# Expert layer: fp32 products replaced by three products of rounded and residual parts, with the experts unrolled

**Profile.** One profiled execution on the slowest core, in us unless ns is written; L12 is line 12 of the kernel. 1 busy time (PEld: TensorE's weight loads), 2 busy tenths in 40 slices (PEclk: granted clock), 3 DMA queues, 4 the chain that ended last, 5 costly groups with the idle time before them and its releaser, 6 DMA issues. The chain is left out here.

```text
span 1779.3 us, 21192 instructions
## 1 busy us (share of the span) xinstructions
PE 1456.7 (82%) x6565; PEld 874.7 (49%) x6565; DVE 923.0 (52%) x1756; ACT 543.3 (31%) x1011; POOL 678.2 (38%) x955
## 2 busy tenths in 40 slices
PE   7999999999999776999699876668679983199950
PEld 4565555555555663445466532224434543077740
DVE  4665665566554557454440379983765534011125
ACT  3444544444454321434322230004313331022100
POOL 4778777878778324000100114552510002500024
PEclk9999999999999888999899888779889985599985
DMA  3321212121213235520000000000423102334313
GB/s 94 83 78 39 64 42 49 42 60 48 47 44 101 83 76 70 134 38 2 1 0 0 1 1 0 0 0 1 111 36 56 20 1 66 113 108 131 97 62 109
DMA packets 73604, 93.81 MB, mean 53 GB/s; under 512 B 15025, under 2 KB 50882, under 8 KB 73154
## 3 DMA queue, kind: packets, MB, share of 16 engines
q1 hardware_dynamic: 70034, 84.30, 19.1%
q0 software_dynamic: 3072, 8.39, 1.5%
q10 hardware_dynamic: 432, 0.26, 0.0%
HBM read 46.00 MB, written 16.91 MB: 35 GB/s over the span
## 5 line engine op out<-in xcount | busy, mean ns | idle before, releaser
L710 ACT ACTIVATE x_tok<-mla_banks 128x512 f32<-128x512 f32 (+3 forms) x384 | 168.4, 489 | 297.3 <-PE mla_banks L603 290.7
L485 POOL TENSOR_TENSOR mla_sums_by_key<-mla_sums_by_key,x_tok 128x512 f32<-128x512 f32 (+3 forms) x256 | 225.2, 901 | 25.2 <-POOL x_tok L462 11.7
L183 POOL TENSOR_TENSOR ln_rstd<-ln_var_eps,minus_half 128x16 f32<-128x16 f32 x6 | 17.5, 2920 | 523.9 <-DVE ln_var_eps L174 523.9
L619 PE MATMUL mla_banks<-x_tok,mla_v_tok 128*64 128x512 f32 (+3 forms) x768 | 145.7, 500 | 23.9 <-POOL x_tok L462 22.7
L783 DVE TENSOR_REDUCE mla_part_max<-mla_banks 128x1 f32<-128x512 f32 (+3 forms) x256 | 132.5, 578 | 59.9 <-PE mla_banks L545 33.9
L602 PE MATMUL mla_banks<-mla_q_split,mla_k_high 128*128 128x512 f32 (+3 forms) x384 | 147.0, 391 | 0.9 <-DMA mla_q_and_shift<-mla_shift_rows 0.7
L1296 ACT ACTIVATE x_scratch<-x_banks 128x512 f32<-128x512 f32 x160 | 90.7, 600 | 136.0 <-PE x_banks L1222 101.6
L603 PE MATMUL mla_banks<-mla_q_and_shift,mla_k_low_and_one 128*128 128x512 f32 (+3 forms) x384 | 130.0, 347 | 0.0
L1357 DVE TENSOR_REDUCE x_neg_max<-x_banks 128x2 f32<-128x308 f32 x256 | 107.3, 471 | 39.4 <-PE x_banks L1189 38.7
L1691 PE MATMUL gla_acc<-gla_q_state,gla_collect 128*128 128x512 f32 x128 | 83.7, 788 | 48.4 <-POOL gla_q_state L1767 48.2
L1767 POOL TENSOR_TENSOR gla_q_state<-gla_state,gla_q_chan 128x1024 f32<-128x1024 f32 x32 | 77.1, 2410 | 112.3 <-DVE gla_state L1888 112.3
(11 more groups left out here) (264 smaller groups left out, 2979.6 us busy)
## 6 DMA issues: line engine op xcount, KB each, us to landing
mla_k_high<-mla_k_high SPq DMA_DIRECT2D x64, 128.0 KB, 2.3
mla_q_and_shift<-mla_q_split SPq DMA_DIRECT2D x64, 128.0 KB, 2.3
mla_inv_sum<-mla_inverse_sums SPq DMA_DIRECT2D x32, 256.0 KB, 3.9
x_q_stack<-x_chan_high SPq DMA_DIRECT2D x64, 128.0 KB
moe_w<-in_moe_w SPq DMA_DIRECT2D x16, 512.0 KB, 6.1
rows_by_expert<-zeros SPq DMA_DIRECT2D x10, 512.0 KB, 4.1
moe_x_expert<-rows_by_expert SPq DMA_DIRECT2D x8, 640.0 KB, 5.0
results_by_expert<-moe_y_expert SPq DMA_DIRECT2D x8, 640.0 KB, 4.0
```

The source lines that it names most:

```text
L485: nc.gpsimd.tensor_tensor(so_far, before, pT[:, slot + h, 0:n], ALU.add).then_inc(add_done, 1)
L619: done = nc.tensor.matmul(outp[HEAD[h], BANK - n:], v[:, half * SEQ_TILES + j, h, :], pT[:, slot + h, 0:n], start=(j == 0), stop=(j == QT ...
L710: nc.scalar.activation(pT[:, c % PR, 0:n], ring_t[:, c % TR, 0:n], ACT.Exp).then_inc(exp_done, 1)
```

**Starting point.**

| what | value |
|---|---|
| median of three runs | 1781.27 us |
| profiled execution, its own time | 1781.06 us |
| its span | 1779.3 us |
| busy over the span | PE 1456.7 us (82%), DVE 923.0 us, ACT 543.3 us, POOL 678.2 us |
| up products, L2054, x256 | 71.9 us busy |
| down products, L2066, x320 | 71.2 us busy |
| copies of transposed tokens, DVE L2198, x32 | 15.0 us, 487 ns mean |
| granted clock from 1530 to 1550 us, PE busy 0.00 us | 0.50 |
| granted clock from 1550 to 1570 us, PE busy 17.17 us | 0.80 |
| granted clock in each 20 us from 1570 to 1710 us | 1.00 |

**Reference program.**

```python
E = 8; K = 2; CF = 1.25; D = 256; F = 512
cap = ceil(CF * T * K / E)                     # 640 rows for each expert
probs = softmax(xf @ router_w + router_b)
topk_p, topk_i = top_k(probs, K)               # then normalised to sum 1
...
buf = buf[:-1].reshape(E, cap, d)              # tokens sorted by expert
h = gelu(einsum('ecd,edf->ecf', buf, w1) + b1[:, None, :], approximate=False)
eo = einsum('ecf,efd->ecd', h, w2) + b2[:, None, :]
...
out = zeros_like(xf).at[st].add(eo_flat[slot] * w)
```

**Patch.** Tokens, weights and the hidden values are each split into a high part, rounded to fp32r, and a low part, the rest rounded to fp32r; each fp32 product becomes three fp32r products (high by high and the two mixed ones). ScalarE rounds weights and hidden values, VectorE subtracts; VectorE does both steps for the tokens. The loop over experts is unrolled on every engine. The order on TensorE becomes up, transposes of the next expert, down. ScalarE rounds the next expert's w1 and w2 after the first and second part of this one's GELUs, and VectorE subtracts them after the hidden values of that part. The hidden tile becomes single, and b2 of all experts is loaded once.

```diff
--- before.py
+++ after.py
@@ -1955,10 +1955,13 @@
         to_row = sb("to_row", [P, K, TILES], I32)
         from_row = sb("from_row", [P, K, TILES], I32)
         xe = sb("x_expert", [P, PER, CT, D])
-        xeT = sb("x_expert_chan", [P, PER, KT, CAP])
+        xe_high, xe_low = (sb("x_expert_" + n, [P, PER, KT, CAP], F32R) for n in ("high", "low"))
         w1, w2 = sb("w1", [P, PER, KT, F]), sb("w2", [P, PER, FT, D])
-        b1, b2 = sb("b1", [P, PER, FT]), sb("b2", [P, PER, D])
-        hidden = sb("hidden", [P, PER, FT, CAP])
+        w1_high, w1_low = (sb("w1_" + n, [P, PER, KT, F], F32R) for n in ("high", "low"))
+        w2_high, w2_low = (sb("w2_" + n, [P, PER, FT, D], F32R) for n in ("high", "low"))
+        b1, b2 = sb("b1", [P, PER, FT]), sb("b2", [P, E, D])
+        hidden = sb("hidden", [P, FT, CAP])
+        h_high, h_low = (sb("hidden_" + n, [P, FT, CAP], F32R) for n in ("high", "low"))
         ye = sb("y_expert", [P, PER, CT, D])
         got = sb("gathered", [P, GR, K, D])
         route = st.enter_context(nc.psum_tensor("moe_route", [P, BANK], F32))
@@ -1971,10 +1974,13 @@
                              "rank_done", "rows_ready"))
         x_loaded = [sem(f"x_loaded{m}") for m in range(PER)]
         w_loaded = [sem(f"w_loaded{m}") for m in range(PER)]
+        b2_loaded = sem("b2_loaded")
         stored = [sem(f"stored{m}") for m in range(PER)]
-        scattered, tp_done, tp_copied, up_done, gelu_done, dn_done, dn_copied = (
-            sem(n) for n in ("scattered", "tp_done", "tp_copied", "up_done", "gelu_done",
+        scattered, tp_done, tp_split, up_done, gelu_done, dn_done, dn_copied = (
+            sem(n) for n in ("scattered", "tp_done", "tp_split", "up_done", "gelu_done",
                              "dn_done", "dn_copied"))
+        w_rounded, w_split, h_rounded, h_split = (
+            sem(n) for n in ("w_rounded", "w_split", "hidden_rounded", "hidden_split"))
         gathered = [sem(f"gathered{n}") for n in range(GR)]
         summed = sem("summed")
         block = st.enter_context(nc.Block())
@@ -1989,27 +1995,27 @@
                 sp.dma_start(w1[:, m, :, :], d["moe_w1"][e].rearrange("(k p) n -> p k n", p=P)).then_inc(w_loaded[m], 16)
                 sp.dma_start(w2[:, m, :, :], d["moe_w2"][e].rearrange("(k p) n -> p k n", p=P)).then_inc(w_loaded[m], 16)
                 sp.dma_start(b1[:, m, :], d["moe_b1_cols"][e]).then_inc(w_loaded[m], 16)
-                sp.dma_start(b2[:, m, :], d["moe_b2"][e].rearrange("(o n) -> o n", o=1).to_broadcast([P, D])).then_inc(w_loaded[m], 16)
 
             for m in range(PER):
                 load_weights(m, m)
+            for e in range(E):
+                sp.dma_start(b2[:, e, :], d["moe_b2"][e].rearrange("(o n) -> o n", o=1).to_broadcast([P, D])).then_inc(b2_loaded, 16)
             sp.wait_ge(scattered, 16 * K * TILES)
             for m in range(PER):
                 sp.dma_start(xe[:, m, :, :], rows[m]).then_inc(x_loaded[m], 16)
 
...
+            for e in range(E):
+                m = e % PER
+                if e + PER < E:
+                    sp.wait_ge(tp_done, (e + 1) * TPS)
+                    sp.dma_start(xe[:, m, :, :], rows[e + PER]).then_inc(x_loaded[m], 16)
+                    sp.wait_ge(w_split, 2 * (e + 1))
+                    sp.wait_ge(gelu_done, (e + 1) * UPS)
+                    sp.dma_start(w1[:, m, :, :], d["moe_w1"][e + PER].rearrange("(k p) n -> p k n", p=P)).then_inc(w_loaded[m], 16)
+                    sp.dma_start(w2[:, m, :, :], d["moe_w2"][e + PER].rearrange("(k p) n -> p k n", p=P)).then_inc(w_loaded[m], 16)
+                    sp.dma_start(b1[:, m, :], d["moe_b1_cols"][e + PER]).then_inc(w_loaded[m], 16)
+                sp.wait_ge(dn_copied, (e + 1) * CT)
+                sp.dma_start(results[e], ye[:, m, :, :]).then_inc(stored[m], 16)
 
         @block.tensor
         def _(pe):
@@ -2025,70 +2031,82 @@
             nc.tensor.matmul(route[:, N:2 * N], before[:, :], ch, start=True, stop=True)
             nc.tensor.matmul(route[:, 2 * N:3 * N], ones[:, :], ch, start=True, stop=True).then_inc(rank_done, 1)
 
...
+            def transposes(e):
+                m = e % PER
+                pe.wait_ge(x_loaded[m], 16 * (e // PER) + 16)
+                for n, (lo, hi, k) in enumerate((lo, hi, k) for lo, hi in PARTS for k in range(KT)):
+                    wait(pe, tp_split, e * TPS + n - 1)
+                    for t in range(lo, hi):
+                        last = nc.tensor.transpose(tp[:, n % 2, (t - lo) * P:(t - lo + 1) * P],
+                                                   xe[:, m, t, k * P:(k + 1) * P], core.ident[:, :])
+                    last.then_inc(tp_done, 1)
+
+            def up_part(e, q):
+                m, (lo, hi) = e % PER, PARTS[q]
+                pe.wait_ge(tp_split, e * TPS + (q + 1) * KT)
+                pe.wait_ge(w_split, 2 * e + 1)
+                for f in range(FT):
+                    n = e * UPS + q * FT + f
+                    wait(pe, gelu_done, n - 2)
+                    for k in range(KT):
+                        for w, x in (w1_high, xe_high), (w1_high, xe_low), (w1_low, xe_high):
+                            last = nc.tensor.matmul(up[:, n % 3, 0:(hi - lo) * P], w[:, m, k, f * P:(f + 1) * P], x[:, m, k, lo * P:hi * P],
+                                                    start=(k == 0 and w is w1_high and x is xe_high), stop=(k == KT - 1 and w is w1_low))
+                    last.then_inc(up_done, 1)
+
+            def down_tile(e, t):
+                m, n = e % PER, e * CT + t
+                q = 0 if t < PARTS[0][1] else 1
+                pe.wait_ge(h_split, e * UPS + (q + 1) * FT)
+                pe.wait_ge(w_split, 2 * e + 2)
+                wait(pe, dn_copied, n - 1)
+                for f in range(FT):
+                    for h, w in (h_high, w2_high), (h_high, w2_low), (h_low, w2_high):
+                        done = nc.tensor.matmul(dn[:, n % 2, 0:D], h[:, f, t * P:(t + 1) * P], w[:, m, f, :],
+                                                start=(f == 0 and h is h_high and w is w2_high), stop=(f == FT - 1 and h is h_low))
+                done.then_inc(dn_done, 1)
+
+            transposes(0)
+            for e in range(E):
+                for q in range(len(PARTS)):
+                    up_part(e, q)
+                if e + 1 < E:
+                    transposes(e + 1)
+                for t in range(CT):
+                    down_tile(e, t)
 
         @block.scalar
         def _(act):
             act.wait_ge(shifted, 1)
             nc.scalar.activation(prob[:, :, :], logit[:, :, :], ACT.Exp).then_inc(exp_done, 1)
 
...
+            def round_weights(e, which):
+                m = e % PER
+                act.wait_ge(w_loaded[m], 48 * (e // PER) + 48)
+                if which == 0:
+                    wait(act, up_done, (e - PER + 1) * UPS)
+                    nc.scalar.copy(w1_high[:, m, :, :], w1[:, m, :, :]).then_inc(w_rounded, 1)
+                else:
+                    wait(act, dn_done, (e - PER + 1) * CT)
+                    nc.scalar.copy(w2_high[:, m, :, :], w2[:, m, :, :]).then_inc(w_rounded, 1)
+
+            for which in range(2):
+                round_weights(0, which)
+            for e in range(E):
+                m = e % PER
+                for q, (lo, hi) in enumerate(PARTS):
+                    for f in range(FT):
+                        n = e * UPS + q * FT + f
+                        act.wait_ge(up_done, n + 1)
+                        if q == 0 and f == 0:
+                            wait(act, dn_done, e * CT)
+                            wait(act, h_split, e * UPS)
+                        nc.scalar.activation(hidden[:, f, lo * P:hi * P], up[:, n % 3, 0:(hi - lo) * P],
+                                             ACT.Gelu, bias=b1[:, m, f:f + 1]).then_inc(gelu_done, 1)
+                        act.wait_ge(gelu_done, n + 1)
+                        nc.scalar.copy(h_high[:, f, lo * P:hi * P], hidden[:, f, lo * P:hi * P]).then_inc(h_rounded, 1)
+                    if e + 1 < E:
+                        round_weights(e + 1, q)
 
         @block.gpsimd
         def _(pool):
@@ -2187,23 +2205,48 @@
             combine(to_row[:, :, :], slot[:, :, :], spare[:, :, :], ALU.add)
             dve.sem_inc(rows_ready, 1)
 
...
+            def split_x(e):
+                m = e % PER
+                wait(dve, up_done, (e - PER + 1) * UPS)
+                for n, (lo, hi, k) in enumerate((lo, hi, k) for lo, hi in PARTS for k in range(KT)):
+                    dve.wait_ge(tp_done, e * TPS + n + 1)
+                    src, cols = tp[:, n % 2, 0:(hi - lo) * P], slice(lo * P, hi * P)
+                    step.after(nc.vector.tensor_copy(xe_high[:, m, k, cols], src))
+                    nc.vector.tensor_tensor(xe_low[:, m, k, cols], src, xe_high[:, m, k, cols].bitcast(F32), ALU.subtract
+                                            ).then_inc(tp_split, 1)
+
+            def split_weights(e, which):
```

(40 more changed lines are left out.)

**Effect.** The edit cost 1.4% of the run time.

The changed kernel takes 1804.3 us (median of four runs, 1803.3 to 1806.44) against 1781.11 us of the kernel before in the same comparison: a ratio of 1.014, 95% interval 1.0125 to 1.0154. It is 23 us slower. The profiled execution has a span of 1802.9 us, 23.6 us more than before. Executions of one kernel agree within 0.5% here and in the experiments, but for one of the four of the kernel with the filled gap, which took 3630.46 us and is left out of its ratio; its cause is open.

What follows compares the result with a forecast made beforehand. TensorE bounds the kernel before; then the split chain sets a 23.7 us period. First splits 3.2, seven periods 166 and last expert 18.5 us make 188 against 162 us: 26 us more, 1807 us, 8 in 10 between 1785 and 1830.

Steps and rivals of the forecast that it cites:

- The products get cheaper: TensorE, per expert: 48 up products 6.8 us, 60 down products 6.9 us, transposes 1.5 us; 15.2 us against 20.1 us before.
- The chain sets the start of the down products: GELUs, roundings, w2 subtraction and token splits delay the next transposes; down products start at 16.2 us, end at 23.1 us.
- ScalarE's term: ScalarE's GELU, wait and rounding take about 1.1 us per group; last hidden copy ends at about 11 us.
- The clock: TensorE's clock partly lowered after some 5 us of idling; with signal delays, the period goes from 23.1 to 23.7 us.
- The sum: Expert stage: 3.2 us first splits, seven periods of 23.7 us (166 us), last expert 18.5 us; 188 us against 162 us.
- The way to the other side: In the expert stage, the chain overlaps better: period near 16 us, about 1747 us; faster by over 0.3% given 0.14.
- The named condition: ScalarE keeps up and VectorE's weight subtraction does not hold up the transposes; period near 16 us, about 1747 us.

**Why the prediction was right.**

The forecast was 1807 us, slower, because the splits on ScalarE and VectorE form a chain that holds up TensorE; 1804.3 us was measured, 23 us above the kernel before. The main cause is that chain, and its place: in seven of eight experts TensorE stood still for 4.51 us before the third and for 0.37 us before the fourth group of transposes of the next expert's tokens, with the down products behind them, because VectorE took the transposed tokens only after it had split the last hidden values, waited for ScalarE's rounding of w2 and subtracted w2. The idling lowered TensorE's clock, which cost about 2.2 us more in each of these experts. With the very same instructions in another order (half of the transposes between the two parts of the up products, half among the down products, and the weight subtractions among and behind the down products) the kernel took 1747.5 us, 32 us less than before the change, and by ratios 57 us less than the changed kernel.

- **The products get cheaper.** Three rounded products were counted at 15.2 us for an expert with its transposes, against 20.1 us before. The kernel with the other order had a period of 15.85 us at full clock with 0.38 us of waiting. This held, and the changed kernel's TensorE was indeed less busy. The gain was there; the gap and the lowered clock outweighed it.
- **The chain sets the start of the down products.** It was put at 16.2 us after the start of the up products; measured 14.4 us (1604.7 to 1619.1 us). Most of the 1.8 us lies in ScalarE's term: a GELU and its rounding were taken at 1.1 us a group, and they took 1.04 us for 384 columns and 0.81 us for 256, so ScalarE's last hidden copy ended at 9.7 us, not 11. The rest is in the copies and subtractions. The up products waited for a GELU once in each of seven experts, 0.39 us.
- **The clock.** A period was given 0.6 us for signal delays and a partly lowered clock together. The lowered clock alone took about 2.2 us: with products of no use filled into the gap, the granted clock stayed at 1.00, the down products ran 0.118 us apart instead of 0.213 us, and the kernel took 1788.8 us although it did more. The rows of before already held the size: the granted clock was 0.50 in the idle stretch ahead of the first expert and 0.80 over the 20 us in which it started, which is 8 us at half clock, 2.3 of them before the first transpose.
- **The sum.** A chain that was 1.8 us too long and a clock that was about 1.6 us too cheap cancelled: the period was forecast at 23.7 us and measured at 23.7 us. The stage was forecast at 188 us and measured at 185.6 us, and here too terms cancelled: the last expert was put at 18.5 us and took 14.3 us (1723.92 to 1738.21 us), since no transposes stand ahead of its down products, while the seven periods took 167.8 us instead of 166 us, mostly because the first ran in part at half clock, and the first splits 3.5 us instead of 3.2 us. The closeness of the total is in part luck; the direction is not.
- **The way to the other side.** It was priced at 1747 us, if the weight subtraction did not hold up the transposes and ScalarE kept up. The kernel with the other order has that period and that time, 15.85 us and 1747.5 us, but it got there by moving the transposes as well. The named condition alone was not enough: with the subtraction of w2 merely moved behind the tokens on VectorE, the gap fell to 2.76 us, the period to 21.2 us and the time to 1786.2 us, so that this one position was worth about 18 us, 12 us of waiting and the rest clock. What remained of the gap is the wait for the last hidden values and the token splits themselves; the forecast did not say that these alone would keep the period far from 16 us.
- **Unrolling and the new order of TensorE's work** were given no cost. With plain fp32 products in the changed kernel's order the time was 1773.6 us, 6 us less than before, so they are no part of the loss.

**What to carry to other kernels.**

When a faster form of product needs its operands prepared by other engines, price the order of those engines' queues and not only their busy time: VectorE was busy for about half of each period and still held up TensorE, because the splits of this expert's last hidden values, which wait for ScalarE, and a weight subtraction that nobody waited for yet stood ahead of a copy that TensorE needed. Moving the subtraction alone took away 18 us, moving the transposes too 57 us. Put the work of the next unit where its consumer's wait can't reach this unit's products (between tiles that already have their operands), and the work nobody waits for last. A gap on TensorE is paid twice when it is long enough to lower the clock: here 4.9 us of standing still cost about 2.2 us more, nearly all of it in the products after it.

**What the runs showed of the hardware that was not expected.**

- After a gap of 4.51 us the clock was at half for about 6 us in each of seven experts. After gaps of 2.76 us (w2 moved behind the tokens) the same program lowered it by varying amounts, so that its periods ran from 20.8 to 22.2 us with the same instructions in each. The clock can't be read off the length of such a gap alone.
- Back to back rounded products of 256 columns on new weights each time started 0.213 us apart at 1.2 GHz, and 0.118 us apart at 2.4 GHz, in the down products of the changed kernel. 256 cycles are 0.213 us and 0.107 us at these clocks, so full clock made them 1.8 times as fast, not 2 times.
